# Expert feed-forward with the first layer computed transposed and its weights fetched per tile

## The edit

The hidden tile is computed with its features on partitions: four matmuls, each with a 128 x 128 chunk of `w1` as the stationary operand and the turned rows as the moving one. So the four transposes go, and the bias is per partition: VectorE adds it while it moves the tile from PSUM to SBUF, and ScalarE's Gelu follows. `w1`, with `b1` in four more columns, is no longer held in SBUF for all experts: SyncE fetches the 128 x 516 block of the tile's expert into one of six slots, behind the tile's rows, at an offset that it works out from the place of the rows; the lists are spaced 8192 rows apart for that (4224 before). The second layer's output has two PSUM buffers, and its wait looks one tile further back. The small copy of the token numbers moves from VectorE to ScalarE. The table of biases that is split into three bf16 parts at the start holds `b2` alone.

```diff
-CAP = TOK + P
+CAP = 2 * TOK
+WROW = FF + FC
...
-        BW = NE * (FF + P) // P
+        BW = NE
         bf = sb("bf", [P, 3, BW]); bp = sb("bp", [P, 3, BW], BF16)
-        bias = sb("bias", [P, NE * (FF + P)], BF16)
+        bias = sb("bias", [P, NE * P], BF16)
...
-            sp.dma_start(bf[:, 0, :], b12).then_inc(S["bias_in"], 16)
-            sp.dma_start(w1s[:, :], w1).then_inc(S["experts_in"], 16)
+            sp.dma_start(bf[:, 0, :], b2).then_inc(S["bias_in"], 16)
             sp.dma_start(w2s[:, :], w2).then_inc(S["experts_in"], 16)
...
                     sp.dma_start(xr[:, slot, :], lists[bass.ds(at, P), :]).then_inc(rows_in[slot], 16)
+                    row = at // CAP * P
+                    sp.dma_start(w1t[:, slot, :], w1b[bass.ds(row, P), :]).then_inc(w1_in[slot], 16)
...
-                        e = pe.value_load(tab[0:1, 1, bass.ds(t, 1)], min_val=0, max_val=NE - 1)
-                        experts[s] = e
+                        slot = par * GT + s
+                        pe.wait_ge(w1_in[slot], 16 * (k + 1))
                         if not whole or t >= GT:
-                            at_least(pe, S["gelu"], t - GT + 1)
-                        mm(ps[:, 1 + s, :], ones3[:, :], bias[:, bass.ds(e * FF, FF)], start=True, stop=False)
+                            at_least(pe, S["biased"], t - GT + 1)
                         pe.wait_ge(S["rowT_copied"], t + 1)
-                        mm(ps[:, 1 + s, :], xrT[:, s, :], w1s[:, bass.ds(e * FF, FF)],
-                           start=False, stop=True).then_inc(S["hidden"], 1)
+                        for c in range(FC):
+                            last = mm(ps[:, 1 + s, c * P:(c + 1) * P], w1t[:, slot, c * P:(c + 1) * P],
+                                      xrT[:, s, :], start=True, stop=True)
+                        last.then_inc(S["hidden"], 1)
...
-                    if not whole or (1 <= t < NT + 1):
-                        sb_ = (s - 1) % GT
-                        pe.wait_ge(S["gelu"], t)
-                        if not whole or t - 1 >= GT:
-                            at_least(pe, S["hidT_copied"], t - GT)
-                        for c in range(FC):
-                            last = tr(ps[:, 4 + sb_, c * P:(c + 1) * P], hg[:, sb_, c * P:(c + 1) * P], ident)
-                        last.then_inc(S["hidT"], 1)
                     if not whole or (2 <= t < NT + 2):
...
-                        if not whole or t > 2:
-                            at_least(pe, S["res_ready"], t - 2)
-                        mm(Y, ones3[:, :], bias[:, bass.ds(e * P + NE * FF, P)], start=True, stop=False)
-                        pe.wait_ge(S["hidT_copied"], t - 1)
+                        Y = ps[:, 4 + (par * GT + s) % 2, 0:P]
+                        if not whole or t > 3:
+                            at_least(pe, S["res_ready"], t - 3)
+                        mm(Y, ones3[:, :], bias[:, bass.ds(e * P, P)], start=True, stop=False)
+                        pe.wait_ge(S["gelu"], t - 1)
...
+                if not isinstance(t, int) or t >= NX:
+                    at_least(act, S["ids_kept"], n - 1)
+                A(tnew[:, slot:slot + 1], xr[:, slot, P + 1:ROW], ACT.Identity)
                 A(xrT[:, s, :], ps[:, 0, 0:P], ACT.Identity).then_inc(S["rowT_copied"], 1)
...
+                    if not whole or t + 1 < NT:
+                        copy_rows(t + 1, n + (s + 1) // GT, (s + 1) % GT, (par * GT + s + 1) % NX)
                     if not whole or t < NT:
-                        act.wait_ge(S["hidden"], t + 1)
+
+                        act.wait_ge(S["biased"], t + 1)
                         if not whole or t >= GT:
-                            at_least(act, S["hidT"], t - GT + 1)
-                        A(hg[:, s, :], ps[:, 1 + s, :], ACT.Gelu).then_inc(S["gelu"], 1)
-                    if not whole or t + 1 < NT:
-                        copy_rows(t + 1, (s + 1) % GT)
+                            at_least(act, S["y_ready"], t - GT + 1)
+                        A(hT[:, s, :], hp[:, s, :], ACT.Gelu).then_inc(S["gelu"], 1)
...
-                    if not whole or 1 <= t < NT + 1:
-                        sb_ = (s - 1) % GT
-                        dve.wait_ge(S["hidT"], t)
-                        if not whole or t - 1 >= GT:
-                            at_least(dve, S["y_ready"], t - GT)
-                        V.tensor_copy(hT[:, sb_, :], ps[:, 4 + sb_, :]).then_inc(S["hidT_copied"], 1)
+                    if not whole or t < NT:
+
+                        slot = par * GT + s
+                        dve.wait_ge(S["hidden"], t + 1)
+                        if not whole or t >= GT:
+                            at_least(dve, S["gelu"], t - GT + 1)
+                        V.tensor_tensor(hp[:, s, :].rearrange("p (c q) -> p c q", c=FC),
+                                        ps[:, 1 + s, :].rearrange("p (c q) -> p c q", c=FC),
+                                        w1t[:, slot, FF:WROW].unsqueeze(2).to_broadcast([P, FC, P]),
+                                        ALU.add).then_inc(S["biased"], 1)
...
-                        V.tensor_copy(tnew[:, slot:slot + 1], xr[:, slot, P + 1:ROW])
-                        V.scalar_tensor_tensor(rsd[:, slot, :], ps[:, 7, 0:P], xr[:, slot, P:P + 1],
+                        V.scalar_tensor_tensor(rsd[:, slot, :], ps[:, 4 + slot % 2, 0:P], xr[:, slot, P:P + 1],
                                                xr[:, slot, 0:P], ALU.mult, ALU.add).then_inc(S["res_ready"], 1)
```

More of the change, by code:

```diff
@@ L80, in decoder_program @@
 def decoder_program(nc, x_t, x_tok, ctx_t, wz_t, wx_t, wdt_t, small, a_log, wout_t, wqkvo_t,
-                    wred_t, wg, w1, w2, b12, consts, out):
+                    wred_t, wg, w1b, w2, b2, consts, out):
     ctx = ExitStack()
@@ L90, in decoder_program @@
         lists = nc.dram_tensor("expert_lists", [(NE + 1) * CAP, ROW], F32, kind="Internal").ap()
-        bias_parts = nc.dram_tensor("bias_parts", [3, NE * (FF + P)], BF16, kind="Internal").ap()
+        bias_parts = nc.dram_tensor("bias_parts", [3, NE * P], BF16, kind="Internal").ap()
         ps = ctx.enter_context(nc.psum_tensor("ps", [P, 8, 512], F32))
@@ L101, in decoder_program @@
         wqkvo = sb("wqkvo", [P, 4, P]); wred = sb("wred", [16, P]); wgs = sb("wgs", [NE, 16])
-        w1s = sb("w1s", [P, NE * FF]); w2s = sb("w2s", [P, NE * FC * P])
+        w2s = sb("w2s", [P, NE * FC * P])
         CW = 2 * P + HV + 32 + 4 + 39 * 8 + 4
@@ L146, in decoder_program @@
         ge = sb("ge", [1, 2, NT * NE]); tab = sb("tab", [1, 2, NT], I32); pad_at = sb("pad_at", [1, NE], I32)
-        BW = NE * (FF + P) // P
+        BW = NE
         bf = sb("bf", [P, 3, BW]); bp = sb("bp", [P, 3, BW], BF16)
-        bias = sb("bias", [P, NE * (FF + P)], BF16)
+        bias = sb("bias", [P, NE * P], BF16)
         NX = 2 * GT
-        xr = sb("xr", [P, NX, ROW]); xrT = sb("xrT", [P, GT, P])
-        hg = sb("hg", [P, GT, FF]); hT = sb("hT", [P, GT, FF])
+        xr = sb("xr", [P, NX, ROW]); w1t = sb("w1t", [P, NX, WROW]); xrT = sb("xrT", [P, GT, P])
+        hp = sb("hp", [P, GT, FF]); hT = sb("hT", [P, GT, FF])
         rsd = sb("rsd", [P, NX, P]); ot = sb("ot", [P, NX, P])
@@ L170, in decoder_program @@
             "gate_exp onehot pos_ready idx_ready pads_out pad_ready counts table_ready "
-            "dve act pool rowT rowT_copied hidden gelu hidT hidT_copied y_ready res_ready var3 rstd3 "
-            "shift3 out_ready").split()}
+            "dve act pool rowT rowT_copied hidden biased gelu y_ready res_ready var3 rstd3 "
+            "shift3 out_ready ids_kept").split()}
         xt_in = [sem(f"xt_in{p}") for p in range(2)]
@@ L177, in decoder_program @@
         rows_in = [sem(f"rows_in{k}") for k in range(NX)]
+        w1_in = [sem(f"w1_in{k}") for k in range(NX)]
         final_out = [sem(f"final_out{k}") for k in range(NX)]
@@ L484, in _ @@
             mm(W0[:, 0:NE], ones_b[:, :], seen[:, 1, :], start=True, stop=True).then_inc(S["counts"], 1)
-            XT, Y = ps[:, 0, 0:P], ps[:, 7, 0:P]
+            XT = ps[:, 0, 0:P]
             pe.wait_ge(S["table_ready"], 1)
-            pe.wait_ge(S["experts_in"], 32)
+            pe.wait_ge(S["experts_in"], 16)
             pe.wait_ge(S["bias_back"], 32)
@@ L496, in turn_rows @@
                 tr(XT, xr[:, slot, 0:P], ident).then_inc(S["rowT"], 1)
-            experts = {}
             turn_rows(0, 0, 0)
@@ L502, in group @@
                 whole = isinstance(n, int)
-                if whole and n == NG - 2 or not whole and par == 1:
-                    experts.clear()
                 for s in range(GT):
@@ L521, in group @@
                             turn_rows(t + 1, k if par == 0 else k + 1, (1 - par) * GT)
-                    if not whole or (1 <= t < NT + 1):
-                        sb_ = (s - 1) % GT
-                        pe.wait_ge(S["gelu"], t)
-                        if not whole or t - 1 >= GT:
-                            at_least(pe, S["hidT_copied"], t - GT)
```

(31 more changed lines are left out.)

## The computation

```python
# x, ctx: 32 sequences x 128 tokens x 128 features, float32
x = _layernorm(x + _L0_attn_ref(x, ...))          # mixer; its scan does not depend on x here
x = _layernorm(x + _L0_xattn_ref(x, ctx, ctx, ...))  # cross attention, softmax over the 8 heads
x = _layernorm(x + _L0_ffn_ref(x, ...))

def _L0_ffn_ref(hidden_states, w_red, wg, w1, b1, w2, b2):   # E, D, F = 8, 128, 512
    x = hidden_states.reshape(-1, c)
    logits = (x @ w_red) @ (wg / norm(wg)).T
    gates = softmax(logits); idx = argmax(gates); scores = gates[idx]
    h = gelu(einsum('td,edf->etf', x, w1) + b1[:, None, :], approximate=False)
    y = einsum('etf,efd->etd', h, w2) + b2[:, None, :]
    return take(y, idx) * scores
```

## Baseline

| what | before |
| --- | --- |
| time, median of 3 runs | 398.54 us (398.12 to 402.14) |
| profiled execution | 398.5 us, span 396.6 us |
| TensorE matmul busy | 311.2 us (78%) |
| VectorE busy | 277.5 us (70%) |
| GpSimd busy | 217.5 us (55%) |
| ScalarE busy | 170.6 us (43%) |
| expert table ready / first rows turned | 262.35 us / 268.57 us |
| start of the last second layer | 376.86 us |
| first issue of the last scatter | 387.81 us |

### Profiler output for the unedited kernel

The page is one execution under the profiler, slowest core; times in us unless marked ns, Lnnn a source line. Parts: engine busy times, 40 slices in busy tenths (PEclk is TensorE's granted clock), DMA queues, the critical chain, the costliest instruction groups (busy, mean ns, idle before and its releaser), DMA issues. The chain is left out here.

```text
span 396.6 us, 7454 instructions
## 1 busy us (share of the span) xinstructions
PE 311.2 (78%) x2306; PEld 224.4 (57%) x2320; DVE 277.5 (70%) x720; ACT 170.6 (43%) x321; POOL 217.5 (55%) x168
## 2 busy tenths in 40 slices
PE   2305489999999999989999975307999999999910
PEld 2104256668766777747776744204777777778700
DVE  2896169888899898998998997331656666566610
ACT  1300356467664767637647331203344434444410
POOL 6502317859388888778866675440033454435561
PEclk9999799999999999999999996557999999999975
DMA  6920120201102021010000000021011111111000
GB/s 195 414 86 23 37 81 0 80 1 23 60 2 92 16 74 34 2 33 23 2 27 2 29 0 29 27 86 37 23 45 50 42 46 51 50 42 42 30 25 0
DMA packets 14629, 19.43 MB, mean 49 GB/s; under 512 B 3425, under 2 KB 9973, under 8 KB 14339
## 3 DMA queue, kind: packets, MB, share of 16 engines
q1 hardware_dynamic: 11622, 14.46, 11.7%
q0 software_dynamic: 2400, 4.30, 3.4%
q10 hardware_dynamic: 576, 0.27, 0.2%
HBM read 14.16 MB, written 5.32 MB: 49 GB/s over the span
## 5 line engine op out<-in xcount | busy, mean ns | idle before, releaser
L1075 POOL TENSOR_TENSOR E<-E,re 128x1024 f32<-128x1024 f32 x31 | 72.7, 2357 | 10.3 <-DVE re L853 10.3
L390 PE MATMUL ps<-E,cst 128*128 128x128 f32 x512 | 64.3, 279 | 5.0 <-ACT E L564 5.0
L390 PEld LDWEIGHTS ps<-E,cst 128*128 128x128 f32 x512 | 59.6, 192 | 10.7 <-ACT E L564 8.4
L1027 DVE COPY hT<-ps 128x512 f32<-128x512 f32 x39 | 27.0, 692 | 35.1 <-PE ps L528 33.4
L708 ACT ACTIVATE hg<-ps 128x512 f32<-128x512 f32 x39 | 23.3, 597 | 60.7 <-PE ps L515 60.7
L564 ACT ACTIVATE E<-E 128x1024 f32<-128x1024 f32 x32 | 33.8, 1056 | 33.4 <-DVE E L843 33.4
L1157 POOL DMA_INDIRECT out<-ot,tix x39 | 38.9, 998 | 12.8 <-issue 10.4
L1146 POOL TENSOR_TENSOR rs<-ve,mh 128x3 f32<-128x3 f32 x13 | 11.5, 882 | 62.8 <-DVE ve L818 62.8
L515 PE MATMUL ps<-w1s,xrT 128*128 x78 | 41.7, 617 | 2.2 <-ACT xrT L696 1.4
L540 PE MATMUL ps<-w2s,hT 128*128 x312 | 43.4, 282 | 0.0
L835 DVE TENSOR_REDUCE mx<-ps 128x128 f32<-128x1024 f32 x32 | 38.3, 1196 | 2.3 <-PE ps L381 2.3
(11 more groups left out here) (179 smaller groups left out, 558.5 us busy)
## 6 DMA issues: line engine op xcount, KB each, us to landing
xr<-expert_lists SPq DMA_DIRECT2D x39, 65.0 KB, 1.8
xt<-in_x_t SPq DMA_DIRECT2D x8, 256.0 KB, 3.4
xk<-in_x_tok SPq DMA_DIRECT2D x8, 256.0 KB, 3.6
ct_in<-in_ctx_t SPq DMA_DIRECT2D x8, 256.0 KB, 3.0
w1s<-in_w SPq DMA_DIRECT2D x1, 2048.0 KB, 9.9
w2s<-in_w SPq DMA_DIRECT2D x1, 2048.0 KB, 14.7
out<-ot,tix POOLq DMA_INDIRECT x39, 2.3
expert_lists<-x,idx POOLq DMA_INDIRECT x32, 2.4
```

The costliest lines, as they stand in the source:

```text
L390: last = mm(ps[:, 2 * (j % 2), 0:P], ident, E[:, j, h, :], start=(h == 0), stop=(h == H - 1))
L1075: G.tensor_tensor(E[:, j, :, :], E[:, j, :, :], re[:, j % 2, :].unsqueeze(1).to_broadcast([P, H, P]), ALU.mult).then_inc(S["attn_ready"], 1)
```

## A guess before measuring

TensorE was taken to set the pace of the expert part, with the engines close to each other after the change. Sum: 398.5 - 20 (steps) + 2.5 (first weights, tail) - 1 (beginning) = 380 us, range 373 to 390 us.

## Measured

Faster: a run takes 3.5% less time than it did.

The changed kernel takes 386.44 us (384.79 to 387.0) and the kernel before 400.34 us over all its runs by then; the ratio is 0.9646 with a 95% interval of 0.9572 to 0.9721. The profiled execution has a span of 382.9 us (396.6 us before).

What follows compares the result with a forecast made beforehand.

Steps and rivals of the forecast that it cites:

- the first layer costs the same either way: Expert part, TensorE: two matmuls of 617 ns become eight instructions, 1.1 us together a tile, about the same cost.
- six slots are enough for the fetches: Expert part, SyncE's fetches: six slots leave about three tiles for a fetch, enough for the landings of rows and weights.
- The strongest way to a slower kernel: Rows and weights land one after the other in 5.2 us; 3.1 us a tile, about 414 us; slower by over 1%: 0.05.
- the size of the step: Expert part: a tile falls from 2.7 to 2.15 us, saving 0.55 us on some 36 tiles, 20 us.
- the landing of the first weights: Start of the expert part: the first tile waits for 258 KB of weights, landing in about 3.4 us; costs 1.5 us.
- the beginning: Kernel start: resident weights and the larger bias table are no longer brought in, 1 us less.
- the tail: End of the kernel: GpSimd's scatters keep their speed, which costs 1 us.

## Looking back

### Why the prediction was right, and where its sum was off

The prediction was 380 us with a range of 373 to 390 us; 386.4 us came, a gain of 3.5% (interval 2.8 to 4.3%).

**The main cause.** The expert part was set by TensorE's own instruction stream, and the change takes four transposes and a 512-column bias matmul out of each tile. The floor of a step, start to start where nothing waits, fell from 2.62 to 2.01 us, the mean from 2.69 to 2.23 us behind the fourth tile. That this is nearly all of the gain was shown by adding the work back to the changed kernel, as results that nothing reads: with the four transposes alone it took 394.9 us instead of 385.5 us, and with the bias matmul as well 399.96 us beside 400.69 us for the kernel before (0.9938 to 0.9995), with every step at 2.65 or 2.66 us. Of the 16.3 us that the 35 steps behind the fourth tile gave, 15.0 us went with this work; the other 1.3 us, the waits that the kernel before had in some steps (up to 3.09 us long), stays gone, and which part of the change took them away was not tested.

**Right: the first layer costs the same either way.** It was taken from the second layer's rows, 1.1 us a tile; it measured 1.16 us. VectorE's add with a per-partition bias took 690 ns, as the copy did.

**Right: six slots are enough for the fetches.** The strongest way to a slower kernel was that the fetches of rows and weights would set the step at 3.1 us. From the seventh tile on they did not set it at all: SyncE issued the first six pairs of fetches 1.7 us apart, less than a step, and with 33 of the 39 weight fetches left out, the traffic fell from 174 to 57 GB/s and the time from 385.5 to 385.1 us.

**Off: the size of the step.** The prediction forecast 2.15 us a tile, from a need of 1.9 us on TensorE, and a gain of 20 us. The need was 2.7 us, which is the mean step with its waits, less 0.8 us: the transposes at their busy duration of 0.60 us, which overlaps the next instruction, and half of 0.39 us for the bias matmul. From start to start the transposes are worth 0.44 us and the bias matmul 0.21 us, the first layer costs 0.04 us more, and the need goes from 2.62 to 2.01 us. On top of it come 0.22 us of waits on average, 7.8 us over the 35 steps (0.07 us a step before). 5.1 us of them stand in the eleven steps that lead to the first tile of a group of three, where there is a new hand-over: ScalarE's copy of the token numbers waits once a group for VectorE's number table, and the copy of the turned rows, which TensorE needs, stands behind it. In the timeline of the changed kernel:

```profile
312.24 0.17 DVE L1046 COPY tix<-tnew 128x3 uint32<-128x3 uint32 x1
...
312.52 0.20 ACT L691 ACTIVATE tnew<-xr 128x1 uint32<-128x1 f32 x1 [1.03 <-DVE tix L1046]
312.63 0.26 ACT L692 ACTIVATE xrT<-ps 128x128 f32<-128x128 f32 x1
312.94 0.97 PEld L515 LDWEIGHTS ps<-xrT,w1t 128*128 128x128 f32 x8 [0.49 <-ACT xrT L692]
```

ScalarE waits 1.03 us, and TensorE's weight load 0.49 us behind it. With that copy moved back to VectorE, the first such steps fell from 2.33 to 2.01 us, but in the profiled execution, the slowest of four, a later wait of 3.44 us for output scatters took it back. The kernel took 383.7 us, 1.8 us less, which its interval does not tell from nothing. The rest of the 0.22 us was not taken apart. In all, the 35 steps behind the fourth tile gave 16.3 us; 0.55 us a step would have been 19.3 us.

**Off: the start, for another reason than the one named.** The prediction charged 1.5 us for the landing of the first weights. From the issue of the first rows to the first layer it is 3.28 us, against 3.40 us before: a weight fetch lands in 2.8 us (not 3.4 us) while the rows are fetched, turned and copied. The weights are still what the first layer waits for last, 0.34 us after the row copy has ended, but the 512-column bias matmul that stood there before is gone, so nothing was lost. What the start loses is behind that. The first three steps take 9.57 us (7.63 us before), where a gain was counted. The windows view of the kernel before:

```profile
270.00:272.00 2.00, 2.00 (x4) 0.66 (x3) 0.00 (x0) 0.74 (x2) 0.00 (x0) 0.50 0.23 52
272.00:274.00 2.00, 1.70 (x7) 0.69 (x6) 0.00 (x0) 0.71 (x3) 0.00 (x0) 0.85 0.27 63
```

and of the changed kernel, where the granted clock is the third column from the end:

```profile
272.00:274.00 2.00, 1.45 (x7) 1.08 (x6) 0.69 (x1) 1.24 (x3) 0.00 (x0) 0.50 0.86 205
274.00:278.00 4.00, 3.45 (x17) 3.08 (x16) 0.69 (x1) 2.04 (x5) 0.00 (x0) 0.50 0.80 203
278.00:280.00 2.00, 2.00 (x12) 1.94 (x11) 0.69 (x1) 1.00 (x3) 0.00 (x0) 0.52 0.13 50
```

Before, TensorE was busy 2.00 of the 2 us from 270 to 272 us, and the clock rose from half (1.2 GHz) to full (2.4 GHz) in the next 2 us. After, it pauses between first layers, 1.45 of 2 and 3.45 of 4 us busy, and the clock stays at half until 279.9 us. The Trainium skill, page "TensorE: Matmul & The Clock Gate", section "What's actually happening", says that the throttled clock is the default and that activity releases it. The kernel before agrees, where the clock rose behind a stretch busy throughout. The changed kernel does not follow as simply: measured again, its TensorE was busy 2.00 of 2 us from 272 to 274 us and 6.90 of the 8 us from 272 to 280 us, and the clock was still at half at 280 us. Four matmuls added in the wait ahead raised the clock in time, but it fell again at 274.6 us, after TensorE had been busy 0.15 of 2 us and 1.13 of the next 2 us: the first three steps shrank by about 1 us, and no gain could be told in the time of the kernel. With the transposes and the bias matmul added back, on the other hand, TensorE was busy 3.97 of 4 us, the clock rose within the next 4 us, 5 us after the first layer began, and the three steps took 8.09 us in spite of the added work. So the clock is shown to be a part of the slow start: one step took 1.91 us at the full clock and 2.83 us at half. How much of the whole it is, and what would hold the clock up without added work, stays open.

**Off: the beginning and the tail.** The resident weights and the larger bias table were to give back 1 us at the start; the tile table is ready at 262.74 us, and was at 262.35 us, so nothing came back in these two executions. But the table of the changed kernel measured again was ready at 264.3 us, so one pair of executions can neither show nor exclude a term of 1 us. The tail was to lose 1 us and lost 0.2 us from the last first layer to the end.

The account, between the two profiles: 18.5 us were forecast and 13.7 us came. The steps gave 16.3 - 1.9 = 14.4 us instead of 20 us, 5.6 us short; the start came out as summed (+0.5 us) by luck, because the 1.5 us for the weights did not come and the 1 us back did not show either, and the tail cost 0.8 us less than charged. 5.6 - 0.8 = 4.8 us. The other 1.6 us of the distance to 386.4 us is that the profiled execution of the changed kernel, 384.8 us, lies that much below its median.

### What to carry to other kernels

When an engine is the pace, size a removed instruction by the distance from its start to the next start in the timeline, not by its busy duration: here 0.44 for 0.60 us, and 0.21 for 0.38 us. When the busiest engine is relieved, look for the hand-overs that stand in the same order as the new critical copy, here a 0.2 us side copy with a wait of its own: of the 0.61 us removed from a step, 0.15 us came back as added waits. Adding the removed work back, as work that nothing reads, tests where a gain comes from: what the time does not give up again belongs to something else.

### What the hardware showed that was not expected

- TensorE's granted clock can stay at half through a stretch in which its matmul records cover 3.45 of 4 us, and with matmuls added ahead of the first tile it fell back from full while TensorE was at work again, busy 1.13 of 2 us, after 3 us with next to none.
- Fetching 258 KB for each tile, some 170 GB/s through the whole expert part, did not show in the time: without 33 of the fetches the kernel took 385.1 us instead of 385.5 us. It did show in other transfers, which were off the path: output scatters landed in 2.7 us with all fetches and in 2.3 us without the 33.
- A kernel in which TensorE has more to do ran more evenly: with the transposes and the bias matmul added back, the steps were 2.65 or 2.66 us without exception behind the fourth tile, where the kernel before, with a floor of 2.62 us, had steps of up to 3.09 us.
